# A language-model tower on one core: scan inputs in three PSUM banks, one attention normalisation, gates by block, ranks ahead of logits, and unfolded row sums in batch 0

**Trace summary.** How to read it: one execution, slowest core, us unless ns; L and a number is a source line. 1 busy time by engine, 2 the same in 40 slices (tenths; PEclk the granted TensorE clock), 3 DMA queues, 4 the chain that set the end, 5 groups by cost and what they waited for, 6 DMA issues and landing times.

```text
span 5017.7 us, 61655 instructions
## 1 busy us (share of the span) xinstructions
PE 3728.3 (74%) x17013; PEld 2297.0 (46%) x17013; DVE 3247.5 (65%) x11285; ACT 2152.8 (43%) x6166; POOL 3233.8 (64%) x3222
## 2 busy tenths in 40 slices
PE   5686778876689667885789668976788688766656
PEld 3333344343455444563456345544456355544522
DVE  4477666558775778569766777577856852364155
ACT  1354444343345434453445334543445354544321
POOL 1377664456677767676777767776767777777700
PEclk9898879887798878897889779987889798977766
DMA  1011111121122212221222112221122122211200
GB/s 24 21 50 51 45 46 39 39 58 49 46 58 69 60 45 54 65 66 43 53 58 71 54 46 57 71 60 45 54 65 66 48 61 71 62 51 51 61 1 1
DMA packets 240286, 255.19 MB, mean 51 GB/s; under 512 B 183521, under 2 KB 184193, under 8 KB 239938
## 3 DMA queue, kind: packets, MB, share of 16 engines
q0 software_dynamic: 102400, 209.92, 15.1%
q1 hardware_dynamic: 129090, 31.86, 2.8%
q10 hardware_dynamic: 8448, 9.44, 0.6%
HBM read 249.93 MB, written 1.05 MB: 50 GB/s over the span
## 4 chain that ended last, share of the span: by engine, by line
PE 39%; DVE 33%; POOL 11%; issue 7%; DVEq 5%; ACT 4%; DMA 0%; POOLq 0%; ACTq 0%
POOL rows L613 11%; PE bank L727 8%; PE bank L798 5%; PE bank L813 4%; DVE mwork L1768 4%; PE bank L677 3%; PE bank L689 3%; DVE weight L1657 3%; DVE mwork L1774 2%; DVE look L1605 2%; DVE xzg L1723 2%; PE bank L872 2%; ACT rows L1100 2%; PE bank L947 2%; DVEq L1766 1%
## 5 line engine op out<-in xcount | busy, mean ns | idle before, releaser
L613 POOL DMA_INDIRECT rows<-in_kv_table,ids_now x3200 | 3213.5, 1004 | 1464.5 <-issue 995.3
L1100 ACT ACTIVATE rows<-rows,w_ring 128x128 f32<-128x128 f32 x3200 | 1002.1, 393 | 93.6 <-DMA rows<-in_kv_table,ids_now 91.3
L727 PE MATMUL bank<-rows,idf 128*128 128x128 f32 x5632 | 756.5, 298 | 99.6 <-DVE rows L1471 87.4
L727 PEld LDWEIGHTS bank<-rows,idf 128*128 128x128 f32 x5632 | 745.3, 214 | 175.9 <-DVE rows L1471 107.3
L1657 DVE SCALAR_TENSOR_TENSOR weight<-bank,weight 128x512 f32<-128x512 f32 x448 | 309.7, 691 | 630.2 <-PE bank L820 619.9
L798 PE MATMUL bank<-weight,tab 128*128 128x512 f32 x896 | 513.8, 658 | 7.6 <-DVE weight L1657 7.6
L1151 ACT ACTIVATE weight<-bank 128x512 f32<-128x512 f32 x448 | 265.1, 592 | 523.4 <-PE bank L798 512.8
L813 PE MATMUL bank<-part,pick 128*128 128x512 bf16 x1344 | 411.6, 420 | 71.8 <-DVE weight L1657 69.9
L1107 ACT ACTIVATE k_now<-bank 128x64 f32<-128x64 f32 x200 | 44.5, 222 | 856.3 <-PE bank L727 856.3
L942 PE MATMUL bank<-bc,spread 128*128 128x512 bf16 x256 | 114.0, 445 | 374.0 <-DVE mwork L1774 369.3
L1244 ACT ACTIVATE mwork<-dt,negA 128x512 f32<-128x512 f32 x256 | 183.3, 717 | 370.8 <-DVE mwork L1768 210.3
(11 more groups left out here) (303 smaller groups left out, 6106.6 us busy)
## 6 DMA issues: line engine op xcount, KB each, us to landing
rows<-in_kv_table,ids_now POOLq DMA_INDIRECT x3200
tab<-in_kv_table SPq DMA_DIRECT2D x448, 64.0 KB
mwork<-in_W_gT ACTq DMA_DIRECT2D x8, 1024.0 KB, 5.6
out<-h ACTq DMA_DIRECT2D x8, 128.0 KB, 2.0
xzg<-in_ids_by_feature SPq DMA_DIRECT2D x1, 512.0 KB, 3.6
eW<-in_L_ffn_W SPq DMA_DIRECT2D x2, 256.0 KB
wqpk<-in_L_ffn_Wq_pk SPq DMA_DIRECT2D x2, 128.0 KB
wq<-in_L_ffn_Wq SPq DMA_DIRECT2D x2, 128.0 KB
```

The source lines that it names most:

```text
L613: pool.indirect_dma_start(rows[:, slot, k, :], None, A["kv_table"], bass.IndirectOffsetOnAxis(ap=ids_now[:, parity, c:c + 1], axis=0),).th ...
L727: last = mm(bank[0][:, 0:2 * D], idf[:], rows[:, slot_of(b, j, hd), k, :], start=(k == 0), stop=(k == n - 1))
L1100: last = ac(rows[:, slot, k, :], rows[:, slot, k, :], ACT.Copy, scale=w_ring[:, t % RING, c:c + 1])
```

**Old kernel.**

| what | value |
|---|---|
| median of 3 runs | 5019.51 us (5014.78 to 5039.3) |
| the profiled execution: its time, its span | 5019.51 us, 5017.7 us |
| TensorE matmuls busy | 3728.3 us (74%) |
| VectorE busy | 3247.5 us (65%) |
| GpSimd busy | 3233.8 us (64%) |
| ScalarE busy | 2152.8 us (43%) |
| granted TensorE clock, mean | 0.847 |
| the chain of work that ended last | PE 39%, DVE 33%, POOL 11%, issue 7% |

**Computes.**

```python
# product-key memory and its causal attention (8 heads, b=8, n=512)
kv_scores, indices = _pk(x, Wq_pk, pk_keys)           # top 16 of 64 x 64 keys
ind = indices + offsets[None, None, :, None]
k = jnp.einsum('bnhk,bnhkd->bnhd', kv_scores, keys_table[ind])
v = jnp.einsum('bnhk,bnhkd->bnhd', kv_scores, values_table[ind])
attn = softmax(where(causal, einsum('bihd,bjhd->bhij', q, k), neg))
out = jnp.einsum('bhij,bjhd->bhid', attn, v)

# selective scan, forward and backward (Di=128, 16 states)
xz = hidden_states @ W_in.T
xz = xz + (jnp.mean(xz, axis=1, keepdims=True) @ W_g.T + b_g)
x_f, z_f, x_b, z_b = jnp.split(xz, 4, axis=-1)        # each goes through silu
dt = jax.nn.softplus(dt_low @ W_dt.T + b_dt)
def step(h, xs):
    u_t, dt_t, B_t, C_t = xs
    h = h * jnp.exp(dt_t[..., None] * A) + (dt_t * u_t)[..., None] * B_t[:, None, :]
    return h, jnp.einsum('bdn,bn->bd', h, C_t)
y = (scan of step + u * D) * silu(z)
```

**Modification.**

- Scan: B and C, which TensorE spreads over the partitions for each of the 16 states, are written to banks 4, 5 and 6 in turn (before: B in 4 and 6, C in 5). B of a state is now written in its own step instead of the step before, and the sum of the state's output is taken one step later.
- Softplus in four VectorE steps instead of two; the schedule gives the steps new places.
- Attention: the outputs of the eight heads stay side by side in bank 7 and are normalised in one reciprocal and one multiply, instead of in a pair for each head. Scores are issued two heads ahead instead of one.
- Gates: one sigmoid over 2048 columns becomes four over 512; blocks 0 and 2 are done before the scan, blocks 1 and 3 in states 4, 5, 8 and 9 of the first direction.
- Dense step: the rank matmul of chunk c-1 is issued ahead of the logits of chunk c and the accumulation of chunk c-2, instead of behind them.
- Batch 0: VectorE's fold of 16 rows to 4 is gone, and TensorE sums 16 rows, as it does in all other batches.

The diff, without the renaming of `folds` to `opening` and without the constants and semaphores that fall away:

```diff
...
@@ -70,11 +69,12 @@
 TURN_AT = 0.2
 ATTEND_STEPS = HEADS + 5
-GATES_STEPS, OUT_STEPS, EXPERTS_STEPS = 8, 2, 12
+GATES_STEPS, OUT_STEPS, EXPERTS_STEPS = 10, 2, 12
 DI, NST, RANK = 128, 16, 16
-DIRECTION_STEPS = NST + 6
+SOFTPLUS_STEPS = 7
+DIRECTION_STEPS = SOFTPLUS_STEPS + NST + 2
 CHUNK_STEPS = TILES // 2 + 4
 CHUNK_AFTER = 6
...
@@ -184,9 +184,9 @@
         oT = sb("oT", [P, 4, P])
         negmax = sb("negmax", [P, 2])
-        psum_row = sb("psum_row", [P, 4])
+        psum_row = sb("psum_row", [P, HEADS])
         qz = sb("qz", [P, HEADS, P])
-        rrow = sb("rrow", [P, 1])
+        rrow = sb("rrow", [P, HEADS])
...
@@ -466,7 +466,8 @@
             load_wg(0)
             turn = lambda i: (ATTEND_STEPS, 22 + 6 * i)
-            weights = [turn(3), (GATES_STEPS, 34), (DIRECTION_STEPS, 29), turn(0), (DIRECTION_STEPS, 29),
+            halves = [(SOFTPLUS_STEPS, 20), (NST + 2, 29)]
+            weights = [turn(3), (GATES_STEPS, 28), *halves, turn(0), *halves,
                        (OUT_STEPS, 20), turn(1), (EXPERTS_STEPS, 30), turn(2)]
             rest = evenly(DENSE_REST, DENSE_AT) + [0] * (UNITS - DENSE_AT)
...
@@ -487,7 +488,7 @@
             batch(B - 1, (tower(B - 1), paced(weights[:-1], (TPB - 1) * GATHER) + [5, 5, ATTEND_STEPS - 10] + [0] * 3),
                   (dense(B - 1, DENSE_STEPS - DENSE_REST, DENSE_STEPS), rest),
-                  (last, [0] * (TPB - 1) * GATHER + [0, 0, 0, 3, 2, 0]))
+                  (last, [0] * (TPB - 1) * GATHER + [0, 0, 0, 2, 2, 0]))
             store(B - 2)
             for _ in many(last, mamba_experts(B - 1)):
...
@@ -716,16 +717,11 @@
                 m = unit(b, j, hd)
-                if folds(b):
-                    pe.wait_ge(folded, m + 1)
-                else:
-                    pe.wait_ge(weighed, m + 1)
-
+                pe.wait_ge(weighed, m + 1)
                 pe.wait_ge(*bank0_free[0])
-                n = FOLD if folds(b) else TOPK
-                for k in range(n):
+                for k in range(TOPK):
                     last = mm(bank[0][:, 0:2 * D], idf[:], rows[:, slot_of(b, j, hd), k, :],
-                              start=(k == 0), stop=(k == n - 1))
+                              start=(k == 0), stop=(k == TOPK - 1))
                 last.then_inc(summed, 1)
                 bank0_free[0] = (kv_sb, m + 1)
...
@@ -806,6 +802,10 @@
                         if h > 0:
                             pe.wait_ge(v_sb, passes(b, h))
+                    if 1 <= c <= CHUNKS:
+                        pe.wait_ge(E_in, n)
+                        mm(bank[1 + (c - 1) % 2][:, :], pick[:, CHUNK * (c - 1):CHUNK * c], rank[:, h, :],
+                           start=True, stop=True).then_inc(X_ps, 1)
                     if c >= 2:
                         pe.wait_ge(W_in, n - 1)
...
@@ -815,10 +815,6 @@
                     if c >= 2:
                         add_rows(h, c - 2)
-                    if 1 <= c <= CHUNKS:
-                        pe.wait_ge(E_in, n)
-                        mm(bank[1 + (c - 1) % 2][:, :], pick[:, CHUNK * (c - 1):CHUNK * c], rank[:, h, :],
-                           start=True, stop=True).then_inc(X_ps, 1)
                 def turn_values(h):
...
@@ -867,9 +863,8 @@
                 def mix_values(u):
                     pe.wait_ge(a_Tsb, g + u + 1)
-                    pe.wait_ge(a_norm, g + u)
                     for j in range(i + 1):
-                        last = mm(bank[7][:, 0:D], probT[:, u % 2, j, :], val[:, par, j, u, :],
+                        last = mm(bank[7][:, D * u:D * u + D], probT[:, u % 2, j, :], val[:, par, j, u, :],
                                   start=(j == 0), stop=(j == i))
                     last.then_inc(a_o, 1)
...
@@ -882,10 +877,11 @@
                 pe.wait_ge(aq_sb, t + 1)
                 scores(0)
+                scores(1)
                 yield
                 for u in range(HEADS):
-                    if u + 1 < HEADS:
-                        scores(u + 1)
+                    if u + 2 < HEADS:
+                        scores(u + 2)
                     turn_probs(u)
                     if u > 0:
...
@@ -893,7 +889,7 @@
                 yield
-                pe.wait_ge(a_norm, g + HEADS)
+                pe.wait_ge(a_norm, t + 1)
                 for c in range(4):
                     last = pe.transpose(bank[6][:, P * c:P * c + P], o_now[:, P * c:P * c + P], idf[:])
...
@@ -930,23 +926,24 @@
                 n0 = m * NST
+
                 def spread_B(n):
                     if n >= 2:
-                        pe.wait_ge(dBu_in, n0 + n - 1)
-                    mm(bank[4 + 2 * (n % 2)][:, :], spread3[:, n:n + 1].broadcast_to([P, P]), bc3[:],
+                        pe.wait_ge(hC_in, n0 + n - 1)
+                    mm(bank[4 + 2 * n % 3][:, :], spread3[:, n:n + 1].broadcast_to([P, P]), bc3[:],
                        start=True, stop=True).then_inc(B_ps, 1)
                 def spread_C(n):
                     if n >= 1:
-                        pe.wait_ge(hC_in, n0 + n)
-                    mm(bank[5][:, :], spread3[:, NST + n:NST + n + 1].broadcast_to([P, P]), bc3[:],
+                        pe.wait_ge(dBu_in, n0 + n)
+                    mm(bank[4 + (2 * n + 1) % 3][:, :], spread3[:, NST + n:NST + n + 1].broadcast_to([P, P]), bc3[:],
                        start=True, stop=True).then_inc(C_ps, 1)
                 def add_y(n):
                     pe.wait_ge(hC_in, n0 + n + 1)
                     mm(bank[7][:, :], idf[:], hC[:, n % 2, :], start=(n == 0), stop=(n == NST - 1)).then_inc(y_ps, 1)
-                pe.wait_ge(act_in, b + 1)
+                pe.wait_ge(act_in, 2 * b + d + 1)
                 mm(bank[6][:, :], wxpT[:, d, :], xz[:, 2 * d, :], start=True, stop=True).then_inc(xd_ps, 1)
                 yield
...
@@ -955,19 +952,17 @@
                 pe.wait_ge(xd_sb, m + 1)
                 mm(bank[7][:, :], wdtT[:, d, :], dt_low, start=True, stop=True).then_inc(dt_ps, 1)
-                yield
-                yield
+                yield from idle(SOFTPLUS_STEPS - 1)
                 pe.wait_ge(bc_in, m + 1)
-                spread_B(0)
-                pe.wait_ge(sp_e, m + 1)
-                yield
                 for n in range(NST):
+                    spread_B(n)
+                    if n == 2:
+                        pe.wait_ge(sp_e, m + 1)
+                    if n >= 2:
+                        add_y(n - 2)
                     spread_C(n)
-                    if n + 1 < NST:
-                        spread_B(n + 1)
-                    if n > 0:
-                        add_y(n - 1)
                     yield
+                add_y(NST - 2)
                 add_y(NST - 1)
                 yield from idle(2)
...
@@ -1193,7 +1188,7 @@
                     act.wait_ge(a_max, g + u + 1)
                     ac(prob[:, u % 2, 0:w], bank[4 + u % 2][:, 0:w], ACT.Exp, bias=negmax[:, u % 2:u % 2 + 1],
-                       accum_out=psum_row[:, u % 4:u % 4 + 1]).then_inc(a_exp, 1)
+                       accum_out=psum_row[:, u:u + 1]).then_inc(a_exp, 1)
                 act.wait_ge(aq_ps, t + 1)
...
@@ -1229,10 +1224,9 @@
                 yield from idle(2)
                 act.wait_ge(gsh_in, b + 1)
-                for c in range(4):
-                    last = ac(gate[:, c, :], xz[:, c, :], ACT.Exp, bias=ngsh[:, c:c + 1], scale=-1.0)
-                last.then_inc(sig_e, 1)
-                yield from idle(3)
+                for c in (0, 2, 1, 3):
+                    ac(gate[:, c, :], xz[:, c, :], ACT.Exp, bias=ngsh[:, c:c + 1], scale=-1.0).then_inc(sig_e, 1)
+                yield from idle(GATES_STEPS - 5)
             def direction(b, d, tiles):
...
@@ -1253,7 +1247,7 @@
                 act.drain()
                 ac(sp_u, sp_w, ACT.Exp, scale=-1.0).then_inc(sp_e, 1)
-                yield from idle(2)
+                yield from idle(SOFTPLUS_STEPS - 2)
                 act.wait_ge(dt_in, m + 1)
                 decay(0)
...
@@ -1461,17 +1455,7 @@
             def add_up(b, j, hd):
-                if not folds(b):
-                    return
-                slot = slot_of(b, j, hd)
-                dve.wait_ge(weighed, unit(b, j, hd) + 1)
-                n = TOPK
-                while n > FOLD:
-                    n //= 2
-                    last = tt(rows[:, slot, 0:n, :], rows[:, slot, 0:n, :], rows[:, slot, n:2 * n, :], ALU.add)
-                    if n > FOLD:
-                        dve.drain()
-                last.then_inc(folded, 1)
+                pass
             def route_norm(b, lo=0, hi=TPB):
...
@@ -1678,24 +1662,23 @@
                                       negate=True).then_inc(a_max, 1)
-                def normalise(u):
-                    dve.wait_ge(a_o, g + u + 1)
-                    dve.reciprocal(rrow[:], psum_row[:, u % 4:u % 4 + 1])
+                def normalise():
+                    dve.wait_ge(a_o, g + HEADS)
+                    by_head = [P, HEADS, D]
```

(82 more changed lines are left out.)

**Outcome.** Faster: a run takes 4.3% less time than it did.

The changed kernel takes 4809.09 us (median of 4 runs, 4804.99 to 4812.27) where the kernel before took 5020.93 us beside it: a ratio of 0.9572, 95% interval 0.9546 to 0.9598. The spans of the profiled executions are 5017.7 and 4810.4 us, 207.3 us apart.

A forecast was written before the change was run, and what follows sets the result against it. No single engine was taken as the bound, but in-order TensorE-VectorE handshakes. Gains of 135 us (steady batches), 35 (last two), 10 (batch 0) and 5 (end) sum to 185 us: 4835 us, 4725 to 4950 us 8 times in 10.

The forecast's parts named there:

- a quarter of two waits: Steady batches: of 117 us of overlapping waits a quarter, 29 us, counts, less 2 us: 27 us a batch, 135 in five.
- Ranks first takes three matmuls out of the reply: Steady batch: VectorE waits 67.8 us for ranks sent behind three matmuls and an accumulation; issuing ranks first removes those matmuls.
- GpSimd's 387.7 us is not the bound: Steady batch of 543 us: GpSimd's busy time does not limit it; TensorE and VectorE handshakes take 130 us and more.
- their term: Last two batches: same scans and dense steps as steady ones but no routing; gain of 35 us together.
- 10 us forecast: Batch 0 (887 us): 87.4 us of TensorE waits go, 114 us of matmuls come, dense steps quicken; net gain 10 us.
- the price of the added matmuls: Batch 0: TensorE gets 384 more matmuls at 298 ns, 114 us, beside 681 us busy.
- The end behind the last gather: End of the kernel, after the last gather: a gain of 5 us.
- the strongest way to the other side: Freed time lost in next in-order wait; batch 0 TensorE-bound, 114 us for 87: 5045 us; no chance of its own given.

**Why the total was right and two of its terms were not.**

**What made the kernel faster.** The change took idle time out of the handshakes between TensorE and VectorE: 207 us of 5018, with busy times of TensorE and GpSimd all but unchanged and VectorE's 140 us shorter. The largest part is the attention: with its one normalisation and its early scores undone, the kernel took 4885 instead of 4809 us (0.971 instead of 0.957 of the kernel before). Next come ranks first (4858 us without it), the row sums of batch 0 on TensorE (4842 us without it), the three banks (4827 us, at the edge of what was measured) and the gates by block (4819 us, no difference).

**The steady batches: right in size, by other terms than the forecast's.** The forecast took a quarter of two waits, TensorE's for the scan's product and VectorE's for the ranks, less 2 us: 27 us a batch. Measured were 25.1 us (2721.7 to 2596.0 us over five batches). But ranks first gave 6.9 us and the three banks 2.5 us, each undone alone: 9.4 us for the 27. The attention, which the forecast named and gave nothing in its sum, gave 10.3 us, more than any other part: in eight handshakes a tile TensorE waited for the head to be normalised, 150 us of the span before and none after. Whether this wait or VectorE's 11 us less work in the batch brought it is not shown. Some 5 us belong to no single part. So the agreement of 27 and 25.1 us is luck.

**Ranks first takes three matmuls out of the reply: only half so.** VectorE's wait for the ranks in a steady batch was 67.8 us before and 66.1 us after. Beside the other parts the old order makes it 85 us, so the new order does save; but TensorE, which sends the ranks at once, now stands before the exponential (16.7 us in its weight load, 8.3 us in its matmul), for which the forecast allowed 2 us.

**"GpSimd's 387.7 us is not the bound": wrong where the last two batches are concerned, and it cost their term.** The forecast compared GpSimd's busy time with a steady batch, left out the 0.3 us that follow nearly every gather, and did not look at the last two. Busy time and gaps together are 507 us of a steady batch of 543, which left 36 us to gain, 488 of the 492 us of batch 6, and in batch 7 397 of the 398 us up to the last gather. There the other engines' waits are slack. 35 us were forecast for the last two batches, 1.3 us came. With 14 gathers instead of 16 for each head and tile, and all other engines' work kept, these batches fell from 492 to 451 and from 442 to 392 us (one run): GpSimd's stream of gathers is what bounds them. In the steady batches the same cut gave 13 us each (519 to 506 us), so part of what the change freed there is already held back by the gathers. The Trainium skill names such a limit: in "Perfetto Trace Analysis", section 'What "DMA-bound" means', a kernel can be bound by the sequencer of the issuing engine, whose track is then solid with DMA slices that are descriptor generation and not data movement. The trace agrees but for the gaps: in batch 6 gather follows gather, about 1.0 us busy and 0.3 us apart, with 1.8 us of waits for TensorE, while the 16 DMA engines are busy 23% of the time.

**Batch 0: mis-sized, 10 us forecast and 77.9 measured.** In batch 0 VectorE folded 16 rows to 4 before TensorE summed them; the change lets TensorE sum all 16. Two steps failed. First, the price of the added matmuls. The forecast took 384 times 298 ns, 114 us. But 298 ns is the mean of one record from start to end, the profile shows two records for each of these matmuls, and records overlap. The two slips nearly cancel: by the busy time of the whole group, 756.5 us for 5632 records, 384 matmuls are 103 us. Where nothing waits they are less: 16 rows take 3.73 us and 4 rows 1.16 us in the rows below, so 12 more cost 2.6 us and 32 sums 82 us. Second, not even that was added. With the 16-row sums put alone into the kernel before, TensorE was busy 48 us longer, while the 87 us that it had stood idle before the folded rows went whole: batch 0 fell from 947.9 to 909.1 us. The row sums' own busy time grew by 77 us, so TensorE's other work took some 28 us less, at a mean clock of 0.92 instead of 0.86. These are rows of TensorE in batch 0 of the kernel before, a sum of 4 rows behind a fold and one that found its rows ready (8 records each):

```profile
395.61 2.07 PE L727 MATMUL bank<-rows,idf 128*128 128x128 f32 x8 [6.27 <-DVE rows L1471]
...
415.93 1.16 PE L727 MATMUL bank<-rows,idf 128*128 128x128 f32 x8
```

the same two stretches with the granted clock (the third number from the end):

```profile
395.61:397.68 2.07, 2.07 (x9) 2.07 (x10) 1.92 (x15) 0.00 (x0) 1.47 (x2) 0.50 0.18 49
415.93:417.09 1.16, 1.16 (x10) 1.16 (x10) 1.08 (x2) 0.00 (x0) 0.86 (x1) 1.00 0.20 57
```

and this is one of 16 rows (32 records) in the changed kernel:

```profile
397.54 3.73 PE L723 MATMUL bank<-rows,idf 128*128 128x128 f32 x32
```

After 6.27 us of waiting the four matmuls took 2.07 us at a granted clock of 0.50, the lower of the two levels, 1.2 and 2.4 GHz; without a wait ahead of them four took 1.16 us at 1.00. Over batch 0 the granted clock was 0.86 before, 0.92 with the 16-row sums alone, 0.93 in the changed kernel, and 0.87 in the changed kernel with the folds put back. So the clock rises and falls with this part; that it alone made TensorE's other work shorter is argued from these rows, as no run holds it fixed. The Trainium skill has it in "TensorE: Matmul & The Clock Gate", Part 1, "What's actually happening": the throttled state is the default and activity releases the throttle. The trace agrees: the lower level stands behind 6.27 us without a matmul. The folds carry 32 of the 78 us (39 us when left out alone in the kernel before), the attention 20 and the ranks 4. Some 23 us belong to no single part.

**The end behind the last gather: 4.0 us for 5.** From the last gather to the end 252.9 us became 248.9, of which 2.4 us lie behind the last gate sum. They come from the gates by block: the stretch behind the last gate sum is 3.6 us longer when these alone are undone.

**The total.** 185 us were forecast and 207 measured (in the profiled executions), because the misses cancel, which is luck: by the stages of the table 68 us too few in batch 0, against 34 too many in the last two batches, 9 in the steady ones and 3 at the end. And the strongest way to the other side, that batch 0 becomes TensorE's and pays 114 us for 87, came half true: TensorE is now busy 88% of batch 0, but at less than half that price.

**What to carry to other kernels.**

When an engine issues the DMAs, count its gap after each issue as its work: a stage is bound there when busy time and these gaps fill it, whatever the busy share says (76% here). Price added matmuls by the length of a packed run of them, not by the mean of one, and look at the clock of the stretch: matmuls that replace a wait of TensorE can bring back a part of their own cost. The size of a wait in the profile did not rank the parts here: in a steady batch the waits for the ranks, the scan's product and the normalised head were 68, 49 and 22 us, and the parts aimed at them gave 6.9, 2.5 and 10.3 us. Cutting and moving an instruction gave nothing while other work was woven around it.

**What was unexpected in the hardware.**

384 more matmuls in batch 0, which took 77 us of TensorE's time, raised its busy time by 48 us in the kernel before and by 47 us in the changed one (766 us, and 719 with the folds put back), as the work beside them took less, at a clock of 0.92 or 0.93 instead of 0.86 or 0.87: from the kernel before to the changed one the 892 long matmul records of the all-token attention there went from 473 to 463 us. GpSimd left 0.30 us between gathers, nearly always the same, in the steady batches, in which VectorE is busy 73%, and in batch 6, in which it is busy 49%.
